# Final stage of a four-layer graph network: which queue issues its loads and stores, and how many accumulator buffers there are

### What does this kernel compute?

```python
def L3(x, edge_index, edge_attr, W1f, ..., W1n, b1n, W2n, b2n):
    past, future = edge_index
    flow_fwd = mlp(concat(x[future], x[past], edge_attr), W1f, b1f, W2f, b2f)
    fwd_agg = segment_sum(flow_fwd, future, num_segments=N)
    flow_bwd = mlp(concat(x[past], x[future], edge_attr), W1b, b1b, W2b, b2b)
    bwd_agg = segment_sum(flow_bwd, past, num_segments=N)
    return relu(relu(concat(fwd_agg, bwd_agg) @ W1n + b1n) @ W2n + b2n)

out = layernorm(x + L3(x, ...))        # layers 0 to 2 have the same outer form
```

### Which lines change?

The x loads and the output stores of the final stage move from SyncE's queue to GpSimd, in the same order among themselves. SyncE issues only the loads of accumulators, one part after the other, and `back_in` has three buffers instead of two, so that part h waits for the sum of part h-3. The MLP's hidden activations `nh` move out of `arena` to make the room: they take the tile `dst_row`, whose target rows are no longer read by then. The size of `arena` stays the same. Both queues wait for all scatters first. The semaphores of the stores become plain ones.

```diff
-        back_in = part(NB * ROW).rearrange("p (r w b f) -> p r w b f", r=2, w=2, b=NB // 4)
+        back_in = part(3 * NB // 2 * ROW).rearrange("p (r w b f) -> p r w b f", r=3, w=2, b=NB // 4)
         total = part(2 * NB * 32).rearrange("p (r b f) -> p r b f", r=2, b=NB)
-        nh = part(4 * STEP).rearrange("p (r q n) -> p r q n", r=2, q=2)
         x3 = part(2 * NB * 32).rearrange("p (r b f) -> p r b f", r=2, b=NB)
...
+        nh = dst_row.bitcast(F32).rearrange("p r e -> p (r e)")[:, 0:4 * STEP].rearrange("p (r q n) -> p r q n", r=2, q=2)
...
-            for slot in range(RING):
-                uses = len(range((slot - 3 * G) % RING, G, RING))
-                for t in range(T):
-                    sp.wait_ge(scattered[slot][t], 16 * uses)
-
-            def load_back(h, k, lo, size):
-                if h >= 2:
-                    sp.wait_ge(back_sum, past(h - 1))
+            all_scattered(sp)
+            for h, (k, lo, size) in enumerate(PARTS):
+                if h >= 3:
+                    sp.wait_ge(back_sum, past(h - 2))
                 for w, table in enumerate(flows):
-                    sp.dma_start(back_in[:, h % 2, w, 0:size // P, :], table_rows(table, lo, size, ROW)).then_inc(back_in_ld[h % 2], 16)
-            def load_rows(k, lo, size): ...
-            def store_out(k, lo, size): ...
-            for k in range(len(LAST) + 2):
-                if k < len(LAST):
-                    for h, part_ in enumerate(PARTS):
-                        if part_[0] == k:
-                            load_back(h, *part_)
-                    load_rows(k, *LAST[k])
-                if k >= 2:
-                    store_out(k - 2, *LAST[k - 2])
-            for k in (len(LAST), len(LAST) + 1):
-                sp.wait_ge(out_written[(3 * K + k) % 2], past(stored(k)))
+                    sp.dma_start(back_in[:, h % 3, w, 0:size // P, :], table_rows(table, lo, size, ROW)).then_inc(back_in_ld[h % 3], 16)
...
+            def load_rows(k, lo, size):
+                if k >= 2:
+                    pool.wait_ge(yc_ready, past(k - 1))
+                pool.dma_start(x3[:, k % 2, 0:size // P, :], table_rows(flows[0][:, XCOL:XCOL + 32], lo, size, 32))\
+                    .then_inc(x3_in[k % 2], 16)
+            def store_out(k, lo, size):
+                valid = min(size, N - lo)
+                full, left = divmod(valid, P)
+                pool.wait_ge(xn_ready, past(3 * K + k + 1))
+                if full:
+                    pool.dma_start(out[lo:lo + full * P, :].rearrange("(b p) f -> p b f", p=P), xn[:, (3 * K + k) % 2, 0:full, :])\
+                        .then_inc(out_written[(3 * K + k) % 2], 16)
+                if left:
+                    pool.dma_start(out[lo + full * P:lo + valid, :], xn[0:left, (3 * K + k) % 2, full, :]).then_inc(out_written[(3 * K + k) % 2], 16)
+            all_scattered(pool)
+            for k in range(len(LAST) + 2):
+                if k < len(LAST):
+                    load_rows(k, *LAST[k])
+                if k >= 2:
+                    store_out(k - 2, *LAST[k - 2])
+            for k in (len(LAST), len(LAST) + 1):
+                pool.wait_ge(out_written[(3 * K + k) % 2], stored(k))
...
-                v.wait_ge(back_in_ld[h % 2], 16 * len(flows) * (h // 2 + 1))
-                b = back_in[:, h % 2, :, 0:nb, :]
+                v.wait_ge(back_in_ld[h % 3], 16 * len(flows) * (h // 3 + 1))
+                b = back_in[:, h % 3, :, 0:nb, :]
```

More of the change, by code:

```diff
@@ L119, in graph_kernel @@
         S = sb("S", [P, NT])
-        AREA = max(NT, 10 * E + max(NT // 4 + NB * P, (RING * (T + 1) + 1) * XCOL + 32), NB * ROW + 2 * PIECE)
+        AREA = max(NT, 10 * E + max(NT // 4 + NB * P, (RING * (T + 1) + 1) * XCOL + 32), 3 * NB // 2 * ROW + 4 * NB * 32)
         arena = sb("arena", [P, AREA])
@@ L309, in graph_kernel @@
         proj_mm, proj_low, proj_high, proj_written = counter("proj_mm"), counter("proj_low"), counter("proj_high"), counters("proj_written", 2)
-        back_in_ld, back_sum, back_mm = sems("back_in_ld", 2), counter("back_sum"), counter("back_mm")
+        back_in_ld, back_sum, back_mm = sems("back_in_ld", 3), counter("back_sum"), counter("back_mm")
         flow_low, flow_high, nh_mm, nh_ready = counter("flow_low"), counter("flow_high"), counter("nh_mm"), counter("nh_ready")
@@ L314, in graph_kernel @@
         x3_in = sems("x3_in", 2)
-        out_written = counters("out_written", 2)
+        out_written = sems("out_written", 2)
         def groups(eng, lo, hi, body):
@@ L398, in stored, with all_scattered @@
             return 16 * sum(stores_of(i) for i in range(k % 2, k, 2))
+        def all_scattered(eng):
+            for slot in range(RING):
+                uses = len(range((slot - 3 * G) % RING, G, RING))
+                for t in range(T):
+                    eng.wait_ge(scattered[slot][t], 16 * uses)
         def steps(wide):
@@ L519, in sp_program @@
             groups(sp, 0, G, layer3)
-            for slot in range(RING):
-                uses = len(range((slot - 3 * G) % RING, G, RING))
-                for t in range(T):
-                    sp.wait_ge(scattered[slot][t], 16 * uses)
-            def load_back(h, k, lo, size):
-                if h >= 2:
-                    sp.wait_ge(back_sum, past(h - 1))
-                for w, table in enumerate(flows):
-                    sp.dma_start(back_in[:, h % 2, w, 0:size // P, :], table_rows(table, lo, size, ROW)).then_inc(back_in_ld[h % 2], 16)
-            def load_rows(k, lo, size):
-                if k >= 2:
[L535 to L547, removed]
-            for k in range(len(LAST) + 2):
-                if k < len(LAST):
-                    for h, part_ in enumerate(PARTS):
-                        if part_[0] == k:
-                            load_back(h, *part_)
-                    load_rows(k, *LAST[k])
-                if k >= 2:
-                    store_out(k - 2, *LAST[k - 2])
-            for k in (len(LAST), len(LAST) + 1):
-                sp.wait_ge(out_written[(3 * K + k) % 2], past(stored(k)))
+            all_scattered(sp)
+            for h, (k, lo, size) in enumerate(PARTS):
+                if h >= 3:
+                    sp.wait_ge(back_sum, past(h - 2))
+                for w, table in enumerate(flows):
+                    sp.dma_start(back_in[:, h % 3, w, 0:size // P, :], table_rows(table, lo, size, ROW)).then_inc(back_in_ld[h % 3], 16)
         @block.sync
@@ L1679, in normalized @@
                 if n >= 3 * K + 2:
-                    v.wait_ge(out_written[n % 2], past(stored(n - 3 * K)))
+                    v.wait_ge(out_written[n % 2], stored(n - 3 * K))
                 if K < n < 2 * K:
```

### What did one profiled run look like?

One profiled execution on the slowest core, in us unless ns is written; L12 is line 12 of the kernel. 1 busy time (PEld: TensorE's weight loads), 2 busy tenths in 40 slices (PEclk: granted clock), 3 DMA queues, 4 the chain that ended last, 5 costly groups with the idle time before them and its releaser, 6 DMA issues.

```text
span 20189.2 us, 333509 instructions
## 1 busy us (share of the span) xinstructions
PE 16230.2 (80%) x71472; PEld 12737.3 (63%) x71472; DVE 9047.3 (45%) x31626; ACT 8672.4 (43%) x22672; POOL 15004.7 (74%) x15653
## 2 busy tenths in 40 slices
PE   8889899888888887666666668888888888888885
PEld 6666666688888886555555555555555555555553
DVE  8999999822222223666666652222222222222223
ACT  5666666533333333222222224544444444544443
POOL 7777777777777777777777767777777777777774
PEclk6655555555555555565565555555555555555555
DMA  2222211111111112222222233333333333333334
GB/s 50 42 43 42 43 30 28 28 17 17 17 17 17 17 17 24 41 41 41 40 41 41 41 62 77 77 76 77 77 76 77 77 77 77 76 77 77 77 76 116
DMA packets 1789746, 1045.17 MB, mean 52 GB/s; under 512 B 1164662, under 2 KB 1569367, under 8 KB 1789415
## 3 DMA queue, kind: packets, MB, share of 16 engines
q0 software_dynamic: 520000, 415.40, 12.7%
q1 hardware_dynamic: 1238558, 592.62, 12.0%
q10 hardware_dynamic: 31142, 36.64, 0.5%
HBM read 940.58 MB, written 102.47 MB: 52 GB/s over the span
## 4 chain that ended last, share of the span: by engine, by line
POOL 26%; issue 24%; DMA 18%; DVE 14%; PE 11%; DVEq 5%; ACT 1%; POOLq 1%; SPq 0%; ACTq 0%
DMA xs<-rows,idx 11%; POOL arena L627 10%; POOL flows L644 9%; POOL xs L609 7%; DMA flows<-arena,back_idx 6%; PE ps L911 4%; PE ps L857 2%; DVE arena L1593 2%; DVE arena L1591 2%; PE ps L729 2%; DVE arena L1719 2%; DVE arena L1583 2%; DVEq L1526 2%; DVE arena L1581 1%; DVEq L1622 1%
## 5 line engine op out<-in xcount | busy, mean ns | idle before, releaser
L609 POOL DMA_INDIRECT xs<-rows,idx x6250 | 5949.2, 952 | 1941.2 <-issue 1795.9
L644 POOL DMA_INDIRECT flows<-arena,back_idx x3125 | 3029.8, 970 | 957.4 <-issue 881.3
L627 POOL DMA_INDIRECT arena<-flows,idx x3125 | 2998.0, 959 | 987.1 <-issue 947.1
L609 POOL DMA_INDIRECT xs<-in_x,idx x3125 | 2970.0, 950 | 971.1 <-issue 949.6
L1532 DVE TENSOR_TENSOR S<-ps,S 32x64 f32 (+1 forms) x1875 | 401.9, 214 | 6967.7 <-PE ps L1049 4532.2
L865 PEld LDWEIGHTS ps<-onehot,arena 128*128 128x128 f32 (+1 forms) x12500 | 2693.5, 327 | 0.2 <-issue 0.2
L865 PE MATMUL ps<-onehot,arena 128*128 128x64 f32 (+1 forms) x12500 | 2646.3, 409 | 0.0
L729 PE MATMUL ps<-w,arena 65*128 65x256 f32 x6250 | 2378.9, 563 | 161.4 <-ACT arena L1176 139.9
L729 PEld LDWEIGHTS ps<-w,arena 65*128 65x128 f32 x6250 | 1769.3, 289 | 623.4 <-issue 175.7
L911 PE MATMUL ps<-ident,xs 128*64 128x128 f32 x6250 | 1408.8, 407 | 679.3 <-DMA xs<-rows,idx 678.3
L1198 ACT ACTIVATE arena<-iota,rel 128x64 f32<-128x64 f32 x6250 | 1628.1, 335 | 220.7 <-issue 219.8
(11 more groups left out here) (195 smaller groups left out, 25264.5 us busy)
## 6 DMA issues: line engine op xcount, KB each, us to landing
dst_row<-in_dst_tp SPq DMA_DIRECT2D x1250, 160.0 KB
arena<-in_src_tp SPq DMA_DIRECT2D x625, 320.0 KB
xs<-rows,idx POOLq DMA_INDIRECT x6250
arena<-in_featT SPq DMA_DIRECT2D x625, 80.0 KB
xs<-in_x,idx POOLq DMA_INDIRECT x3125
arena<-flows,idx POOLq DMA_INDIRECT x3125
flows<-arena,back_idx POOLq DMA_INDIRECT x3125, 2.1
idx<-in_src SPq DMA_DIRECT2D x2500, 2.5 KB
```

The costliest lines, as they stand in the source:

```text
L609: pool.indirect_dma_start(xs[:, slot, t * w:(t + 1) * w], None, rows[layer][:, :], bass.IndirectOffsetOnAxis(ap=idx[:, slot, t:t + 1], axi ...
L627: pool.indirect_dma_start(xs3[:, slot, at:at + hi - lo], None, flows[slot // 2][:, :], bass.IndirectOffsetOnAxis(ap=idx[:, slot, t:t + 1], ...
L644: pool.indirect_dma_start(flows[slot // 2][:, :], bass.IndirectOffsetOnAxis(ap=back_idx[:, slot, t:t + 1], axis=0), held(slot)[:, t, :], N ...
```

### How long did it take before?

| | us |
|---|---|
| time, median of 3 runs (lowest, highest) | 20187.51 (20184.65, 20190.29) |
| time of the profiled execution | 20191.05 |
| span of the profiled execution | 20189.2 |
| first load of the final stage issued, from the span's start | 19967.12 |
| busy in the span: TensorE, VectorE, ScalarE, GpSimd | 16230.2, 9047.3, 8672.4, 15004.7 |

### What was predicted before the run?

The prediction took VectorE's own order to bound a final-stage piece at 24.9 us, above 19.8 us of DMA. Terms of -36, about -8, -4, +3 and +2 us summed to -43 us: 20145 us, range 20135 to 20165.

### Did it help?

New time over old: 0.9972, so close to no change.

The changed kernel takes 20131.95 us (median of 9 runs, 20127.44 to 20135.03), beside 20190.29 us for the kernel before (9 runs): a ratio of 0.9972 with a 95% interval of 0.9961 to 0.9982, 58 us less. The prediction was 20145 us, 20135 to 20165. The direction was right, and the gain was larger than the range allowed. The profiled execution has a span of 20132.6 us, 56.6 us less than before, and the final stage now begins at 19966.40 us, so nearly all of the difference lies in the stage.

The account below looks back on a forecast made before the run.

Parts of the forecast that it names:

- Three pieces at VectorE's own pace: Final stage: with loads alone on SyncE, VectorE's order bounds a piece at 24.9 us against 36.81; three pieces give -36 us.
- first twelve parts: Start of the final stage: loads bound by transfers and staying so; a third buffer may give 4 us.
- The first wait of the short last piece: Final stage, last piece: VectorE's first wait for loads, about 8 us, is lost.
- GpSimd's issue of the last stores: End of the final stage: issuing the last stores from GpSimd may add 3 us.
- A late fourth part: Final stage, loads of a piece: its fourth part coming late may add 2 us.
- The way to the slower side: Final stage: GpSimd's 2,048-row transfers cost 15.5 us, bounding a piece at 31 us; about 20192 us; slower given 0.07.

### What held of the prediction, and which step failed

**The main cause.** In the kernel before, one queue issued everything in program order, and the loads of the next piece stood behind a store that waits for the normalization of an earlier piece; VectorE then waited about 8 us for the first of them and, with only two buffers to load into, again between parts. With the loads in a stream of their own and a third buffer a piece went from 36.27 to 24.19 us (108.81 and 72.58 us for three), and the first parts of the stage came in 12.9 us sooner. The two halves of the change were run apart on another chip, where the kernel before takes 20147.01 us. Moving the x loads and stores to GpSimd, with two accumulator buffers left as they were, made the kernel 31.7 us faster (27.30 us a piece, the start of the stage no faster); a third buffer alone made it 24.1 us faster (32.57 us a piece), about half of that by the start of the stage. Both together gave 58 us on the first chip.

**Three pieces at VectorE's own pace, -36 us: right in size, with a part of the cause missing.** The prediction let VectorE's program order bound a piece, at 24.9 us, once the loads had SyncE's queue to themselves. A piece takes 24.2 us, the gain is 36.2 us, and VectorE no longer waits for any load there. But the queue alone does not reach it: split with two buffers the three pieces take 81.91 us, so 26.9 of the 36.2 us, because the third part of a piece comes 2.6 to 3.0 us late. The size came out because the change also brought the third buffer, which the prediction counted only for the first twelve parts. Keeping every transfer on SyncE, with three buffers and most of the next piece's loads issued ahead of the x load and the store, gives the same 72.58 us.

**The first wait of the short last piece, -8 us: right.** It gave 7.7 us.

**The first twelve parts "bound by transfers", -4 us: wrong, and this is the step that failed.** The prediction held that transfers set the pace of these parts, so that a third buffer would give only 4 us, a figure that it worked out from no row. They gave 12.9 us (75.55 to 62.68 us from the first load to the first normalized piece): the pace was set by the number of buffers. The stretch of the first parts, kernel before, in a window (its last two numbers are the DMA share and GB/s) and in forty slices of it (busy tenths, GB/s):

```profile
19974.00:20029.00 55.00, 7.74 (x24) 2.48 (x24) 36.79 (x56) 6.01 (x9) 0.00 (x0) 0.53 0.90 289
...
DMA  9706999999699999759967999999899827996996
GB/s 396 262 0 115 392 395 385 395 390 210 96 388 399 255 315 370 270 72 353 390 249 122 386 393 281 187 292 373 264 285 359 324 89 153 391 400 153 349 392 254
```

The same, kernel after, 19974 to 20000 us:

```profile
DMA  9999999999999999999999999999999999999999
GB/s 261 243 353 403 392 401 392 407 390 394 403 392 405 392 403 392 405 390 407 390 403 392 405 390 407 388 401 396 394 403 392 405 392 403 392 405 390 403 394 403
```

Before, the rate is a saw: about 390 GB/s while a part comes in, and dips, most of them to between 72 and 153 and the first to 0, between parts, because with two buffers the next load is issued only when a sum has freed its buffer. The mean of 289 GB/s was no limit of the transfers. The stretch reads a share of 0.90 at 289 GB/s, and after the change 1.06 at 389 GB/s: a share of 0.90 went with three quarters of the later rate. At 389 GB/s a part of 1.44 MB takes about 3.7 us, and VectorE, at 3.6 us a part, waits once for 1.5 us after the first part.

The runs isolate it: the third buffer alone shortened this stretch to 64.11 us, the split alone left it at 75.81 us. Nor did the small rows of x hold the rate down: with them on GpSimd and two buffers the stretch ran at 290 GB/s, with them on SyncE and three buffers the first 26 us after a part had landed ran at 376. The forecast also read a share of 0.55 at 175 GB/s as 19.8 us of transfers in 36 us, which would make 318 GB/s the full rate; after the change all slices but the first three have 388 to 407. That changed nothing, since VectorE's order bounds a piece by either rate.

**GpSimd's issue of the last stores, +3 us: too much.** From the last normalization to the end it is 7.92 us instead of 6.95, so +1.0 us; with every store on SyncE, the queue reordered and three buffers, 6.72 us.

**A late fourth part, +2 us: it did not come.** After the change VectorE has no wait for a load in these pieces.

**The way to the slower side, GpSimd at 15.5 us for a transfer of 2,048 rows: ruled out by the trace.** The fear was that a plain transfer costs GpSimd as much per row as an indirect one, which takes 0.97 us for 128 rows. A plain transfer of 2,048 rows keeps GpSimd for 1.15 to 1.23 us, one of 128 rows for 0.56: sixteen times the rows cost about twice as much. The Trainium skill, "DMA: Bandwidth & Descriptors", section "Anatomy of one DMA — SWDGE (gpsimd) path", calls descriptor generation small and says that many can be emitted before it shows; the trace agrees that it is small, with 0.6 us more for 1,920 more rows.

The missed sizes are 9 us at the start, 2 us at the end and 2 us for the fourth part, all to the same side: 13 us of the 13.6 between the forecast gain of 43 us and the profiled 56.6. The start is most of it.

### What carries over to other kernels?

A queue that issues in program order makes every transfer behind a wait wait too: list what each one stands behind, and put loads that could go ahead of a store that cannot, by another queue or by another order on the same one. Here, with three buffers, the two gave the same 72.58 us for three pieces. Count the buffers as well: with two, the split reached 81.91. The Trainium skill, "DMA: Bandwidth & Descriptors", section "Rules for kernel authors", says that spreading transfers over issuing engines brings no bandwidth; the runs agree, with 260 GB/s over a piece with the split and 261 with the reordering on SyncE alone. And before a stretch is called bound by transfers, look at its rate in fine slices beside the best rate that the trace shows: here dips at the rhythm of the buffers, under a busy share of 0.90, were too few loads in flight, and a third buffer took them away.

### What did the runs show of the hardware?

With GpSimd as the issuer, the 128-byte rows of x and of the output travel in far fewer packets. Queues and packets of the whole page, kernel after:

```profile
DMA packets 1765265, 1045.18 MB, mean 52 GB/s; under 512 B 1139366, under 2 KB 1544101, under 8 KB 1764933
...
q0 software_dynamic: 521056, 418.64, 11.9%
q1 hardware_dynamic: 1213020, 589.38, 11.6%
```

Before it was 1,238,558 packets on the hardware queue and 520,000 on the software queue, of 1,164,662 packets under 512 bytes in all: 25,538 packets left the one, and 1,056 came to the other for the same 3.24 MB, so about 127 bytes a packet on the one and 3 KB on the other. It did not pay here: a transfer of 256 KB landed 3.8 us (x) and 4.2 us (output) after its issue on GpSimd, 3.2 and 3.5 us after it on SyncE in the kernel before, and 3.0 and 3.2 us with three buffers and SyncE's queue reordered; that kernel has the same 72.58 us for three pieces.
